# Feed-forward weights of a fused transformer block: six pieces of 512 KB in place of two whole loads

### Which function is being tuned?

```python
def _attn(xq, xc, Wq, Wk, Wv, Wo, bo):      # 16 heads of 64
    q, k, v = xq @ Wq, xc @ Wk, xc @ Wv      # split into heads
    attn = softmax(einsum("bnhd,bshd->bhns", q, k) * 64 ** -0.5)
    return einsum("bhns,bshd->bnhd", attn, v).reshape(B, N, 1024) @ Wo + bo

def _geglu_ff(x, Wp, bp, Wf, bf):            # Wp 256 x 2048, Wf 1024 x 256
    a, gate = split(x @ Wp + bp, 2)
    return a * gelu(gate) @ Wf + bf

x = _attn(_ln(x, g1, b1), _ln(x, g1, b1), ...) + x      # 2048 tokens as keys
x = _attn(_ln(x, g2, b2), context, ...) + x             # 1601 context tokens as keys
x = _geglu_ff(_ln(x, g3, b3), Wp, bp, Wf, bf) + x
```

### What does the change do?

The single `lff` job of unit 12 becomes six jobs, `lff0` to `lff5`. Four pieces of `wp` go into unit 12, two after its last key copies and two around its row copy and output weights; two pieces of `wf` go into unit 13, after its last key copies. ScalarE waits for the counts of all pieces.

```diff
-for _u in (10, 11, 13,):
+for _u in (10, 11,):
     PLACES[_u] = (...)
@@ unit 12
         "k0 q",
         "lk",
-        "m0 k1 pv lff",
+        "m0 k1 pv",
         "m1 k2 k3",
         "m2",
-        "pv",
-        "m3 pv m4",
+        "pv lff0",
+        "m3 pv m4 lff1",
         "qk v0 m5",
         "v1 v2 m6",
         "m7",
         "sum wk pv v3 row",
-        "pv",
-        "y wo wv",
+        "pv lff2",
+        "y wo wv lff3",
     )
+for _u in (13,):
+    PLACES[_u] = (
+        "k0 q",
+        "lk",
+        "m0 k1 pv",
+        "m1 k2 k3",
+        "m2",
+        "pv lff4",
+        "m3 pv m4 lff5",
         "qk v0 m5",
         "v1 v2 m6",
         "m7",
...
@@ SyncE
                     elif job[0] == "load_ff":
-                        sp.wait_ge(values_used, FIRST_TILE[PAIRS + 2 * PER_QUARTER])
-                        for k in range(2 * CTX_GROUPS):
-                            sp.wait_ge(taken(("ctx", k)), uses["ctx", k])
-                        sp.dma_start(w_p_raw, wp.rearrange("p c n -> p (c n)")).then_inc(up_loaded, 16)
-                        sp.dma_start(w_f_raw, wf.rearrange("p f n -> p (f n)")).then_inc(down_loaded, 16)
+                        n = job[1]
+                        if n == 0:
+                            sp.wait_ge(values_used, FIRST_TILE[PAIRS + 2 * PER_QUARTER])
+                            for k in range(2 * CTX_GROUPS):
+                                sp.wait_ge(taken(("ctx", k)), uses["ctx", k])
+                        piece = slice(n % 4 * FF, (n % 4 + 1) * FF)
+                        if n < 4:
+                            sp.dma_start(w_p_raw[:, piece],
+                                         wp.rearrange("p c n -> p (c n)")[:, piece]).then_inc(up_loaded, 16)
+                        else:
+                            sp.dma_start(w_f_raw[:, piece],
+                                         wf.rearrange("p f n -> p (f n)")[:, piece]).then_inc(down_loaded, 16)
@@ ScalarE
-                        act.wait_ge(up_loaded, 16)
+                        act.wait_ge(up_loaded, 64)
-                        act.wait_ge(down_loaded, 16)
+                        act.wait_ge(down_loaded, 32)
```

More of the change, by code:

```diff
@@ L231 @@
         "lk",
-        "m0 k1 pv lff",
+        "m0 k1 pv",
         "m1 k2 k3",
         "m2",
-        "pv",
-        "m3 pv m4",
+        "pv lff0",
+        "m3 pv m4 lff1",
+        "qk v0 m5",
+        "v1 v2 m6",
+        "m7",
+        "sum wk pv v3 row",
+        "pv lff2",
+        "y wo wv lff3",
+    )
+for _u in (13,):
[7 more added lines that the diff above has]
+        "m3 pv m4 lff5",
         "qk v0 m5",
@@ L345, in jobs_of @@
         if kind == "lff":
-            return [("load_ff",)]
+            return [("load_ff", n)]
         if kind == "ff":
```

### Where does the old version spend its time?

One profiled execution on the slowest core, in us unless ns is written; L12 is line 12 of the kernel. 1 busy time (PEld: TensorE's weight loads), 2 busy tenths in 40 slices (PEclk: granted clock), 3 DMA queues, 4 the chain that ended last, 5 costly groups with the idle time before them and its releaser, 6 DMA issues.

```text
span 557.5 us, 9657 instructions; the slowest of 8 cores (553.5 to 557.5 us)
## 1 busy us (share of the span) xinstructions
PE 525.4 (94%) x3550; PEld 422.1 (76%) x3550; DVE 377.9 (68%) x672; ACT 297.8 (53%) x577; POOL 291.2 (52%) x228
## 2 busy tenths in 40 slices
PE   1699999999999999999999999999999979999877
PEld 1588777878778787787677888778778867776567
DVE  5895747767477674767935457488766746788864
ACT  2456555464554645637364745656464636565631
POOL 5431565736457365573975005675756553777600
PEclk9999999999999999999999999999999988999969
DMA  7623304031040310303121002121221371120000
GB/s 193 179 52 73 75 1 96 1 81 43 11 96 1 85 39 22 85 11 77 37 55 34 29 20 69 31 70 36 63 64 35 101 214 44 36 60 11 0 2 20
DMA packets 21980, 31.40 MB, mean 56 GB/s; under 512 B 3373, under 2 KB 15918, under 8 KB 21678
## 3 DMA queue, kind: packets, MB, share of 16 engines
q1 hardware_dynamic: 21934, 30.79, 21.4%
HBM read 15.53 MB, written 0.26 MB: 28 GB/s over the span
## 4 chain that ended last, share of the span: by engine, by line
PE 85%; DVE 8%; DMA 3%; ACT 1%; issue 1%; SPq 1%; DVEq 0%; ACTq 0%
PE attn_out L820 18%; PE work L874 13%; PE scores L800 11%; PE work L888 11%; PE max_scores L837 9%; PE scores L806 9%; DVE part_max L1165 3%; DMA k_one<-k_both 2%; PE work L900 2%; PE work L926 2%; PE scores L888 2%; PE max_scores L994 2%; PE work L918 1%; DMA v_sb<-x 1%; PE scores L975 1%; DVE v_sb L1146 1%
## 5 line engine op out<-in xcount | busy, mean ns | idle before, releaser
L773 POOL TENSOR_TENSOR sums<-sums,probs 128x512 f32<-128x512 f32 (+1 forms) x194 | 252.4, 1301 | 102.6 <-ACT probs L1020 93.7
L1020 ACT ACTIVATE probs<-scores 128x512 f32<-128x512 f32 (+1 forms) x232 | 133.6, 598 | 94.8 <-PE scores L806 77.8
L1165 DVE TENSOR_REDUCE part_max<-max_scores 128x1 f32<-128x512 f32 (+2 forms) x256 | 147.0, 627 | 28.8 <-PE max_scores L837 26.9
L800 PE MATMUL scores<-q_hi,k_both 128*128 128x256 f32 (+1 forms) x464 | 129.4, 302 | 0.4 <-ACT probs L1020 0.4
L806 PE MATMUL scores<-q_lo,k_one 65*128 65x256 f32 (+1 forms) x464 | 120.9, 284 | 3.3 <-DMA k_one<-k_both 3.3
L1222 DVE TENSOR_TENSOR k_both<-work,k_both 64x512 fp32r<-64x512 f32 (+2 forms) x122 | 76.6, 628 | 56.6 <-ACT k_both L1074 55.2
L800 PEld LDWEIGHTS scores<-q_hi,k_both 128*128 128x128 f32 (+1 forms) x464 | 87.2, 188 | 24.7 <-issue 19.4
L820 PE MATMUL attn_out<-probs,v_sb 128*64 128x256 f32 x824 | 104.1, 387 | 0.0
L806 PEld LDWEIGHTS scores<-q_lo,k_one 65*128 65x128 f32 (+1 forms) x464 | 87.5, 189 | 5.8 <-DMA k_one<-k_both 3.6
L1074 ACT CAST k_both<-work 64x512 fp32r<-64x512 f32 (+2 forms) x122 | 64.9, 532 | 31.4 <-PE work L874 30.1
L773 POOL TENSOR_TENSOR sums<-probs 128x512 f32<-128x512 f32 x16 | 20.6, 1285 | 114.2 <-ACT probs L1020 110.6
(11 more groups left out here) (160 smaller groups left out, 703.9 us busy)
## 6 DMA issues: line engine op xcount, KB each, us to landing
k_one<-k_both SPq DMA_DIRECT2D x64, 128.0 KB, 2.3
k_one<-k_both SPq DMA_DIRECT2D x48, 100.0 KB, 2.2
v_sb<-x SPq DMA_DIRECT2D x4, 512.0 KB, 6.6
w_v<-wv SPq DMA_DIRECT2D x8, 256.0 KB, 2.6
w_q<-wqk SPq DMA_DIRECT2D x16, 128.0 KB, 2.3
w_k_raw<-wqk SPq DMA_DIRECT2D x16, 128.0 KB, 2.3
w_o<-wo SPq DMA_DIRECT2D x16, 128.0 KB, 2.0
v_sb<-wp SPq DMA_DIRECT2D x1, 2048.0 KB, 10.3
```

Of the source, the lines that this page charges most:

```text
L773: nc.gpsimd.tensor_tensor(acc, probs[0:rows, (g - 1) % RING, :] if t == 1 else acc, probs[0:rows, g % RING, :], ALU.add).then_inc(sums_add ...
L800: nc.tensor.matmul(dst, k_both[b][a][:, cut], q_hi[b][a][:, :], start=True, stop=False)
L1020: nc.scalar.activation(probs[0:m, g % RING, :], score_banks[g % 2][0:m, :], ACT.Exp, scale=SCALE).then_inc(probs_ready, 1)
L1165: nc.vector.tensor_reduce(part_max[:, a * Q_TILES + i, j:j + 1], max_banks[n % 3][:, 0:width], AX.X, ALU.max).then_inc(max_taken, 1)
```

### How fast was the old version?

| what | value |
|---|---|
| time, median of 3 runs (lowest, highest) | 561.02 us (560.24, 562.35) |
| time of the profiled execution | 559.93 us |
| its span on the slowest core, core 4 | 557.5 us |
| spans of the 8 cores | 555.8, 555.1, 554.5, 555.1, 557.5, 555.3, 557.4, 553.5 us |
| busy share on core 4: TensorE, VectorE, ScalarE, GpSimd | 94%, 68%, 53%, 52% |
| wait of TensorE for `k_one` at L806 after 400 us, cores 0 to 7 | 2.9, 1.9, 2.5, 2.2, 3.3, 2.4, 2.6, 2.2 us |
| `wp` load, 2048 KB, issue to landing | 10.3 us |
| `wf` load, 1024 KB, issue to landing | 15.5 us |
| `k_one` copies, 100 KB, median over the kernel, issue to landing | 2.2 us |
| TensorE busy from 425 to 450 us, core 4 | 25.00 of 25.00 us |

### What was predicted before the run?

TensorE was taken to bound the kernel around the change; 3.30 us of hole and 1.2 us of slow clock, checked as 4.5 us, gave the slowest core about 4 us: 561.0 - 4.0 = 557.0 us, range 555.0 to 559.6.

### What happened to the run time?

Faster: a run takes 0.97% less time than it did.

| | before | changed |
|---|---|---|
| time, median (lowest to highest), 4 runs each | 560.63 us (559.76 to 562.35) | 555.28 us (554.82 to 556.25) |
| profiled execution, span of its slowest core | 557.5 us (core 4) | 553.9 us (core 3) |
| spans of cores 0 to 7 | 555.8, 555.1, 554.5, 555.1, 557.5, 555.3, 557.4, 553.5 | 552.1, 550.8, 552.2, 553.9, 551.3, 551.4, 551.6, 551.6 |
| wait for key copies at unit 13, cores 0 to 7 | 2.9, 1.9, 2.5, 2.2, 3.3, 2.4, 2.6, 2.2 | none on any core |

The ratio is 0.9903 (95% interval 0.9875 to 0.9931): faster by 5.35 us of 560.63. In the jobs of the experiments one execution of the kernel before (604.9 us) and one each of two other kernels (610.85 and 622.85 us) ran slowly, with a low granted clock on four of the cores; they count in the medians given there, not in the ratios.

The account below looks back on a forecast made before the run.

Parts of the forecast that it names:

- the wait at the first score tile of unit 13: TensorE's only long hole near the change, 3.30 us until key copies queued behind both weight loads land; expected to go whole.
- the 3 MB: Both whole weight loads, issued at 441.1 us ahead of the last four key copies; said to take 13 us.
- the first two pieces: 1 MB behind unit 12's last key copies, issued about 446 us, through at 451 to 452, before the row copy at 452.5.
- The feared wait of the row copy behind the third piece: Unit 13's row copy held up on the shared queue: 5 us wait plus slow clock, 564 us; slower given 0.04.
- the third and fourth piece: Issued at about 453 and 455 us, through before the next key copies at 461.9 us.
- The last two pieces: Issued behind unit 13's key copies at about 475 us; nothing waits for them before unit 14's end.
- the slow clock behind the hole: Granted clock 0.85 and 0.81 in two windows around the hole, 3.4 us lost; counted as 1.2 us, part being idle time.
- A check that misled: Row copy to row copy: 25.1 us over unit 12's end, 29.6 us over the hole; 4.5 us for hole and clock.
- shorter holes belong to cores that end earlier: Other cores' holes are 1.9 to 3.3 us, the shorter on earlier-ending cores, so the slowest core gains about 4 us.

### Why was the prediction right?

The forecast was 557.0 us, in a range of 555.0 to 559.6, and faster; measured were 555.28 us.

**Right: where the time lay.** It said that TensorE bounds the kernel there and that its one long hole was the wait at the first score tile of unit 13, for key copies queued behind 3 MB of weights. The main cause of the gain is that this wait goes, and with it the slow clock that followed: the wait was 1.9 to 3.3 us on the eight cores before and is none on any after. With the same two whole loads, unsplit, moved behind the row copy of unit 12 the kernel took 555.22 us, the same as the change; with six pieces left at the old place it took 562.44 us, slower than before. The order in the queue makes the gain, not the pieces. One size was misread on the way: the 3 MB were said to take 13 us, and on the slowest core they took 15.9 us from the first issue to the last landing, the last key copy 17.0 us.

**Right: that the new places cause no new wait.** It counted the first two pieces (1 MB, right behind unit 12's key copies) through by 451 to 452 us and the row copy free of them; on core 4 they landed at 448.1 us, and the row copy was issued at 451.8. With all 3 MB at that place the row copy did wait, up to 2.5 us, and the kernel took 559.19 us; so a place before the row copy is free only for part of the bytes, as the change has it. The feared wait of the row copy behind the third piece did not come: that piece is issued after it.

**Wrong, without a price: the times of the later pieces.** It put the third and fourth piece through before the next key copies, at 461.9 us, a time read from the old kernel with its hole in it. Without the hole those copies were issued at 456.45 us on core 4, the fourth piece landed at 460.5, and the two copies took 3.1 and 4.0 us in place of 2.2. Nobody waited, as unit 14, which needs them, starts only after the row copy issued at 475.2 us. The last two pieces went out at 468.8 us and not at 475.

**Too small: the slow clock behind the hole.** It counted 1.2 us for this and 4.0 us in all. On the slowest core of the profile the stretch from the row copy of unit 13 to that of unit 14 became 6.2 us shorter: 3.3 us of hole, and 2.9 us for a clock at half speed until about 464 us and the restart. On the six cores whose clock fell this second part was 1.7 to 2.9 us, on the two where it held 0.3 us. The granted clock of 0.85 and 0.81 in the two windows from 450 to 470 us is 3.4 us of lost clock, and that was the better start: the clock fell at about 457.0 us and TensorE went on at 458.2, so only 0.6 us of it lay in idle time, where the forecast had taken off 2.2. The measured gain of the kernel is 5.35 us, so 1.35 us were missed; on core 4 this term was 1.7 us short.

**A check that misled.** The forecast checked its 4.5 us (3.3 of hole, 1.2 of clock) by the time from row copy to row copy: 29.6 us over the hole less 25.1 us for the stretch before it. The two stretches do not hold the same work: unit 12 has two value jobs (20 matmuls) and unit 13 a short one (5), and without the hole its stretch takes 23.4 us. The check should have given 6.2 us; it agreed with a term that was too small because it was itself 1.7 us short, which is chance.

**Half right: the slowest core.** It said that shorter holes belong to cores that end earlier and took 4.0 us for the slowest. Core 6 had a hole of 2.6 us and a span of 557.4 us, 0.1 us under the slowest. After the change the spans of seven cores lie between 550.8 and 552.2 us; which core is last is then set elsewhere, in the profiled execution by a start 3.7 us later on core 3.

### What carries over to other kernels?

A large load on a queue that also carries small, urgent copies costs nothing while it lands before those copies are needed; count the bytes ahead of the urgent copy and the time until its reader wants it, and move the load behind the copy before cutting it up. A hole of 2 to 3 us on TensorE can cost nearly as much again in slow clock, so price it from a stretch of the same work without the hole, not from a neighbour with another job list. Take landing times from the slowest core, and leave room: the same 2 MB took 8.0 to 11.3 us on different cores of one execution, and 7.5 to 12.2 us over this and three other kernels.

### What did the runs show of the hardware that was not expected?

- The fall of the clock does not follow the length of the hole alone: a hole of 1.9 us on core 1 brought it (0.83 in the window from 450 to 460 us), holes of 2.5 and 2.2 us on cores 2 and 7 did not (1.00).
- The clock can fall after the hole is over: on core 0 TensorE went on at 457.55 us and the granted clock fell to 0.50 at about 458.9 us, with TensorE busy.
- The same 4.16 MB held the transfer engines of core 6 for 79.1% of a 22 us stretch in pieces of 512 KB and for 63.9% with two whole loads (68.0 to 79.1% and 63.9 to 69.4% over the eight cores).
- In one execution of the kernel before, the 2 MB load landed after 10.2 to 11.3 us on cores 0, 2, 4 and 6 and after 8.0 to 8.6 us on cores 1, 3, 5 and 7, though all issued it between 440.1 and 442.0 us.
